# Paged attention with residual mixing: both seams between the stages rebuilt

## What was changed

The buffers of the split keys and queries, the mask and their semaphores move to what is shared by all blocks. During the last units of `project` ScalarE rounds the first four query heads and the keys of units 0 and 1, and VectorE takes the remainders after its last unit. The loads of the fresh rows are issued two units earlier and over four units. The scales of tile 0 are moved in `project`, four instructions in each of four units; the rest, two in each of units 4 to 11 of `attend`. The sums are inverted in place, eight columns at a time, once in each sequence, so that what is transposed at the end is already inverted and ScalarE copies it. The output is added in place.

```diff
 # project, sync
-                if v.static() and v.n() == NU - TILES + 3:
+                if v.static() and NU - TILES + 1 <= v.n() <= NU - TILES + 4:
+                    b, values = (v.n() - (NU - TILES + 1)) % 2, v.n() > NU - TILES + 2
                     sp.wait_ge(out_sent[0], 16 * ((NU - TILES) // 4 + 1))
...
 # project, scalar
+                if u.static() and u.n() == NU + 1:
+                    act.wait_ge(sh.q_in[0], 16)
+                    act.wait_ge(w_split, CHUNKS - 1)
+                    nc.scalar.copy(sh.q_hi[:, 0, :, :], group_queries(sh, 0, 0)).then_inc(sh.qhi_done, 1)
+                    act.wait_ge(sh.k_in[0], 16 * PLACES)
+                    for h in range(EARLY):
+                        nc.scalar.copy(key_part(sh.k_hi, Unit(0, h)), head_keys(sh, 0, h)).then_inc(sh.khi_done, 1)
...
 # project, vector
+                first_moves = NU - TILES + 2
+                if u.static() and first_moves <= u.n() < first_moves + BT:
+                    for r in range(R):
+                        move = move_scale(nc, sh, (u.n() - first_moves) * R + r, slice(0, 1))
+                    move.then_inc(sh.scale_moved, 1)
+                if u.static() and u.n() == first_moves + BT:
+                    dve.wait_ge(sh.scale_moved, BT)
+                    negate_scales(nc, sh, slice(0, BT * HK)).then_inc(sh.scale_moved, 1)
             run(dve, step, 0)
+            dve.wait_ge(sh.qhi_done, 1)
+            query_remainder(nc, sh, Unit(0, 0))
+            for h in range(EARLY):
+                dve.wait_ge(sh.khi_done, h + 1)
+                key_remainder(nc, sh, Unit(0, h))
...
 # attend, vector
-                if u.static() and u.n() == 1:
-                    move_scales()
-                if u.static() and u.n() == UNITS - 2:
-                    dve.wait_ge(rt_done, 1)
-                    nc.vector.reciprocal(late.r_rows[:, 0:P], TPf[0:S, P:2 * P]).then_inc(rec_done, 1)
+                w = u.back(4)
+                last = w.static() and w.n() >= UNITS - HK
+                if w.within(UNITS) and (w.slot(HK) == HK - 1 or last and w.slot(HK) == 0):
+                    first, many = (0, 1) if last and w.slot(HK) == 0 else (1, HK - 1) if last else (0, HK)
+                    sums = total[:, bass.ds(w.n(first - w.slot(HK)), many)]
+                    wait(dve, exp_done, w.n(1))
+                    nc.vector.reciprocal(sums, sums).then_inc(sum_inverted, 1)
...
+                if u.static() and 4 <= u.n() < 12:
+                    for i in range(2):
+                        move = move_scale(nc, sh, (u.n() - 4) * 2 + i, slice(1, TILES))
+                    move.then_inc(scale_moved, 1)
+                if u.static() and u.n() == 12:
+                    dve.wait_ge(scale_moved, BT + 1 + 8)
+                    negate_scales(nc, sh, slice(BT * HK, UNITS)).then_inc(scale_moved, 1)
...
-            dve.wait_ge(rt_done, 3)
-            nc.vector.reciprocal(late.r_rows[:, P:5 * P], SP_[0][0:S, 0, :]).then_inc(rec_done, 1)
-            nc.vector.reciprocal(late.r_rows[:, 5 * P:], SP_[0][0:S, 1, 0:3 * P]).then_inc(rec_done, 1)
             dve.wait_ge(o_evac, UNITS // GROUP - 1)
             dve.wait_ge(late.r_first, 16)
...
 # attend, tensor
                     if v.static() and v.n() == UNITS - 1:
+                        wait(pe, sum_inverted, B + 1)
                         turn_sums(SP_[0][0:S, 0, :], range(1, 5)).then_inc(rt_done, 1)
                         turn_sums(SP_[0][0:S, 1, 0:3 * P], range(5, HK)).then_inc(rt_done, 1)
...
 # attend, scalar
+                if v.static() and v.n() == UNITS - 1:
+                    act.wait_ge(rt_done, 3)
+                    nc.scalar.copy(late.r_rows[:, P:5 * P], SP_[0][0:S, 0, :]).then_inc(rec_done, 1)
+                    nc.scalar.copy(late.r_rows[:, 5 * P:], SP_[0][0:S, 1, 0:3 * P]).then_inc(rec_done, 1)
```

More of the change, by code:

```diff
@@ L38 @@
 GROUP = 4
-EVERY = 1
+EARLY = 2
 TOK = B * S
@@ L130, in __init__ @@
         self.w_lo = self.sb("wo_lo_even", [P, HID], F32R)
+        self.wo_raw = self.sb("wo_raw", [P, 2, R, HID])
         self.r_rows = self.sb("r_rows", [S, HK * P])
@@ L158, in __init__ @@
         self.o_raw = sb("o_raw", [P, 2, B, R * S])
-        self.wo_raw = sb("wo_raw", [P, 2, R, HID])
+        with nc.sbuf_tensor("w_raw", [P, 2, KC, NC_], F32) as w_raw:
+            self.w_raw = w_raw
+        self.k_hi = sb("k_hi", [P, 2, KEYS], F32R)
+        self.k_lo = sb("k_lo", [P, 2, KEYS], F32R)
+        self.q_hi = sb("q_hi", [P, 2, GROUP, P], F32R)
+        self.q_lo = sb("q_lo", [P, 2, GROUP, P], F32R)
+        self.seq_f = sb("seq_f", [P, B])
+        self.mask = sb("mask", [P, S + KEYS])
+        self.khi_done, self.klo_done = sem("khi_done"), sem("klo_done")
+        self.qhi_done, self.qlo_done = sem("qhi_done"), sem("qlo_done")
+        self.scale_moved, self.seq_cast, self.mask_zero = sem("scale_moved"), sem("seq_cast"), sem("mask_zero")
         self.attn_in, self.rows_done, self.row_set = sem("attn_in"), sem("rows_done"), sem("row_set")
@@ L211, in sums_buffer, with head_keys, key_part, group_queries @@
     return sh.k_raw[:, par, :, :].rearrange("p a c -> p (a c)")[:, 0:R * TOK].rearrange("p (r t) -> p r t", r=R)
+def head_keys(sh, par, h):
+    at = 1 - h % 2
+    return sh.k_raw[:, par, at:at + NPG, h * PSIZE:(h + 1) * PSIZE]
+def key_part(buf, u):
+    return buf[:, u.slot(2), :].rearrange("p (n c) -> p n c", c=PSIZE)
+def group_queries(sh, par, h):
+    return sh.q_raw[:, par, h * P:(h + GROUP) * P].rearrange("p (e c) -> p e c", c=P)
+def key_remainder(nc, sh, u):
+    par, h = (u.j // HK) % 2, u.j % HK
+    nc.vector.tensor_tensor(key_part(sh.k_lo, u), head_keys(sh, par, h), key_part(sh.k_hi, u).bitcast(F32), ALU.subtract).then_inc(sh.klo_done, 1)
+def query_remainder(nc, sh, g):
+    par, h, gs = (g.j // HK) % 2, g.j % HK, groups_slot(g)
+    nc.vector.tensor_tensor(sh.q_lo[:, gs, :, :], group_queries(sh, par, h), sh.q_hi[:, gs, :, :].bitcast(F32), ALU.subtract).then_inc(sh.qlo_done, 1)
+def move_scale(nc, sh, i, tiles):
+    bl, r = i // R, i % R
+    qs = sh.q_scale[:, :].rearrange("p (t b k) -> p t b k", b=BT, k=HK)
+    qr = sh.q_rs[:, :, :].rearrange("p t (k r) -> p t k r", r=R)
+    return nc.vector.tensor_scalar(qs[r * S:(r + 1) * S, tiles, bl, :], qr[bl * S:(bl + 1) * S, tiles, :, r], SCALE, None, ALU.mult)
+def negate_scales(nc, sh, units):
+    return nc.vector.tensor_scalar(sh.q_nscale[:, units], sh.q_scale[:, units], -1.0, None, ALU.mult)
 def groups_slot(u):
@@ L240, in project @@
         x_lo = sb("x_lo", [P, KC, TOK], F32R)
-        w_raw = sh.wo_raw
+        w_raw = sh.w_raw
         w_hi = sb("w_hi", [P, 2, KC, NC_], F32R)
@@ L372, in step @@
                 sp.dma_start(dst, src).then_inc(out_sent[o], 16)
-                if v.static() and v.n() == NU - TILES + 3:
+                if v.static() and NU - TILES + 1 <= v.n() <= NU - TILES + 4:
+                    b, values = (v.n() - (NU - TILES + 1)) % 2, v.n() > NU - TILES + 2
                     sp.wait_ge(out_sent[0], 16 * ((NU - TILES) // 4 + 1))
-                    for b in range(2):
+                    if values:
+                        load_fresh_v(nc, sh, v_f.rearrange("(b s) c -> b s c", s=S), b, b)
+                    else:
                         load_fresh(nc, sh, kq_f, b, b)
-                        load_fresh_v(nc, sh, v_f.rearrange("(b s) c -> b s c", s=S), b, b)
             run(sp, step, 2)
@@ L544, in _ @@
             nc.vector.tensor_copy(sh.v_row[:, :], page_f[:, :]).then_inc(sh.rows_done, 1)
+            nc.vector.tensor_copy(sh.seq_f[:, :], sh.seq_i[:, :]).then_inc(sh.seq_cast, 1)
+            nc.vector.memset(sh.mask[:, 0:S], 0.0)
+            nc.vector.memset(sh.mask[:, S + CACHED:], 0.0).then_inc(sh.mask_zero, 1)
             def rope_tables():
@@ L606, in attend @@
         v_fresh, q_raw = sh.v_fresh, sh.q_raw
[L607 to L612, removed]
+        k_hi, k_lo, q_hi, q_lo = sh.k_hi, sh.k_lo, sh.q_hi, sh.q_lo
+        seq_f, mask = sh.seq_f, sh.mask
         prob = sb("prob", [P, NS, KEYS])
@@ L629, in attend @@
         vf_in, q_in, o_sent = sh.vf_in, sh.q_in, sh.o_sent
-        scale_moved, first_split = sem("scale_moved"), sem("first_split")
-        khi_done, klo_done, qhi_done, qlo_done = sem("khi_done"), sem("klo_done"), sem("qhi_done"), sem("qlo_done")
+        scale_moved, first_split = sh.scale_moved, sem("first_split")
+        sum_inverted, first_row = sem("sum_inverted"), sem("first_row")
+        khi_done, klo_done, qhi_done, qlo_done = sh.khi_done, sh.klo_done, sh.qhi_done, sh.qlo_done
         s_done, mask_done, max_done, bias_done = sem("s_done"), sem("mask_done"), sem("max_done"), sem("bias_done")
@@ L661, in trips @@
             return u.per(TRIP, plus)
[L663 to L669, removed]
         def places(h):
             return slice(1 - h % 2, 1 - h % 2 + NPG)
[L675 to L682, removed]
         def halves(ap):
             return ap.rearrange("p (a c) -> p a c", a=2)
[L688 to L702, removed]
```

(74 more changed lines are left out.)

15 lines of the change are left out of this document (6 added, 9 removed).

## The program it belongs to

```python
B, S, HID = 32, 32, 512          # 32 sequences of 32 new tokens
D, HQ, HK = 128, 32, 8           # 32 query heads, 8 key heads (4 query heads share one)
q, k, v = x @ Wq.T, x @ Wk.T, x @ Wv.T
q, k = rope(rmsnorm(q, q_norm_w), pos), rope(rmsnorm(k, k_norm_w), pos)
kc, vc = k_cache[block_table], v_cache[block_table]      # 16 pages of 32 rows = 512 keys
scores = einsum('bqhd,bkhd->bhqk', q, concat(kc, k)) / sqrt(D)   # 544 keys, masked
probs = softmax(scores)
o = einsum('bhqk,bkhd->bqhd', probs, concat(vc, v))
x = x + o.reshape(B, S, HQ * D) @ Wo.T
x = x + einsum('bct,bcd->bdt', x, weights[condition])
```

## Baseline

| | us |
|---|---|
| median of 3 runs (lowest, highest) | 1155.88 (1154.87, 1156.74) |
| the profiled execution, its own time | 1156.33 |
| its span | 1154.0 |
| TensorE busy in the span | 1106.5 (96%) |
| VectorE busy in the span | 900.0 (78%) |
| first seam: last transpose of `project` starts on TensorE | 327.34 |
| first seam: first instructions of `attend` start on VectorE, GpSimd, SyncE | 330.34 to 330.38 |
| scores of unit 4 start | 345.83 |
| granted TensorE clock, 335 to 345, and 350 to 360 | 0.50, and 1.00 |
| second seam: last product of `attend` on TensorE, start and length | 957.98, 1.02 |
| ScalarE's last copy of `attend` (`o_out`), start and length | 959.04, 0.58 |
| SyncE's last issue of `attend` (store of `o_out`), start and length | 962.57, 0.55 |
| granted TensorE clock, 950 to 960, and 960 to 970 | 1.00, and 0.56 |
| start to start of matmuls of `finish`, at 967 us, and at 972 us | 0.43, and 0.23 |

### Its profile

The page is one execution under the profiler, slowest core; times in us unless marked ns, Lnnn a source line. Parts: engine busy times, 40 slices in busy tenths (PEclk is TensorE's granted clock), DMA queues, the critical chain, the costliest instruction groups (busy, mean ns, idle before and its releaser), DMA issues. The chain is left out here.

```text
span 1154.0 us, 26597 instructions
## 1 busy us (share of the span) xinstructions
PE 1106.5 (96%) x7128; PEld 976.0 (85%) x7128; DVE 900.0 (78%) x1734; ACT 642.9 (56%) x1433; POOL 673.4 (58%) x727
## 2 busy tenths in 40 slices
PE   7988999999959999999999999999999997999998
PEld 5866788888849999999999999999999996888885
DVE  6299988888878878787887788778877876777776
ACT  4344455555537777777777777777777771000000
POOL 0178898889957676767676767676767640000000
PEclk9999999999969999999999999999999998999999
DMA  6566333343266988888979798989798854687641
GB/s 239 202 181 170 109 120 119 119 140 100 83 182 231 306 271 304 272 310 269 304 257 323 261 309 262 315 263 310 265 309 265 302 186 166 216 265 250 208 155 73
DMA packets 204525, 259.35 MB, mean 225 GB/s; under 512 B 20036, under 2 KB 168004, under 8 KB 202053
## 3 DMA queue, kind: packets, MB, share of 16 engines
q1 hardware_dynamic: 184514, 191.61, 51.0%
q0 software_dynamic: 18432, 67.12, 17.0%
q10 hardware_dynamic: 1538, 0.13, 0.1%
HBM read 218.82 MB, written 39.98 MB: 224 GB/s over the span
## 5 line engine op out<-in xcount | busy, mean ns | idle before, releaser
L895 POOL TENSOR_SCALAR k_hi<-k_raw 128x544 fp32r<-128x544 f32 x256 | 186.4, 728 | 146.4 <-PE scores L780 142.2
L823 PE MATMUL outT<-pT,v_raw 128*128 128x128 f32 x2048 | 270.4, 275 | 0.0
L823 PEld LDWEIGHTS outT<-pT,v_raw 128*128 128x128 f32 x2048 | 248.8, 192 | 0.0
L966 DVE CUSTOM_DVE_ANT_0 prob<-scores,mask 128x544 f32<-128x544 f32 x256 | 184.4, 720 | 66.1 <-PE scores L780 52.1
L854 ACT ACTIVATE prob<-prob,nbias,q_scale 128x544 f32<-128x544 f32 x256 | 215.6, 842 | 13.5 <-DVE nbias L972 10.2
L978 DVE TENSOR_TENSOR k_lo<-k_raw,k_hi 128x544 fp32r<-128x544 f32 x256 | 202.0, 789 | 24.9 <-POOL k_hi L895 23.9
L181 POOL DMA_INDIRECT v_raw<-in_v_c,row_now x128 | 191.8, 1499 | 36.7 <-issue 23.7
L842 ACT COPY pT<-probsT 128x512 f32<-128x512 f32 x256 | 149.9, 586 | 110.7 <-PE probsT L798 105.3
L778 PE MATMUL scores<-k_hi,q_hi 128*128 128x272 f32 x512 | 190.3, 372 | 16.6 <-DVE k_lo L978 16.5
L491 POOL TENSOR_TENSOR o_raw<-o_raw,v_raw 128x256 f32<-128x256 f32 x160 | 142.4, 910 | 28.3 <-ACT o_raw L450 27.7
L798 PE MATMUL probsT<-ident,prob 128*128 128x128 f32 x1024 | 153.8, 273 | 0.4 <-ACT pT L842 0.4
(11 more groups left out here) (113 smaller groups left out, 1895.4 us busy)
## 6 DMA issues: line engine op xcount, KB each, us to landing
k_raw<-in_kT SPq DMA_DIRECT2D x512, 128.0 KB
kq_fresh<-o_raw SPq DMA_DIRECT2D x80, 256.0 KB, 2.3
q_raw<-kq_fresh SPq DMA_DIRECT2D x32, 512.0 KB, 6.6
k_raw<-r_sums SPq DMA_DIRECT2D x7, 2048.0 KB, 11.2
heads_out<-o_out SPq DMA_DIRECT2D x32, 384.0 KB, 2.9
o_raw<-heads_out SPq DMA_DIRECT2D x6, 2048.0 KB, 9.5
wo_raw<-in_w_all SPq DMA_DIRECT2D x11, 1024.0 KB, 5.9
k_raw<-kq_fresh SPq DMA_DIRECT2D x64, 128.0 KB
```

Of the source, the lines that this page charges most:

```text
L823: mm = nc.tensor.matmul(out, v_raw[:, par, c, hd], pT[:, w.slot(2), c * P:(c + 1) * P], start=(c == 0 and w.slot(GROUP) == 0), stop=False, ...
L895: nc.gpsimd.tensor_scalar(split_out(k_hi, u), head_keys(par, h), 1.0, 1.0, ALU.mult, ALU.mult).then_inc(khi_done, 1)
L966: nc.vector.tensor_tensor_reduce(halves(prob[:, p4, :]), scores(v), halves(mask[:, places(h).start * S:places(h).start * S + KEYS]), 1.0, ...
```

## A guess before measuring

TensorE was taken to bound the kernel nearly everywhere (1106.5 us busy of 1154.0), except at two seams. 1155.9 - 7 (first seam) - 7 (second seam) + 1 (between them) = 1143 us, 8 times in 10 between 1138.5 and 1148.5.

## On the chip

New time over old: 0.9893, so faster.

| | before | after |
|---|---|---|
| median, us (lowest to highest) | 1155.38 (1154.56 to 1156.74), 4 runs | 1142.88 (1142.35 to 1144.62), 4 runs |
| ratio, 95% interval | | 0.9893 (0.9882 to 0.9905) |
| the profiled execution, its own time and its span | 1156.33, 1154.0 | 1142.35, 1140.5 |
| last product of the projections starts | 323.06 | 321.41 |
| last transposes of `project` start | 327.34 | 328.07 |

The change makes the kernel 1.07% faster, 12.4 us of 1155.4. Both seams are shorter. The stretches that give time back are visible too: the last transposes of the projections come later than before, though the products in front of them ended 1.65 us earlier, and between units 0 and 17 of attention the lead shrinks from 7.0 to 5.4 us. From there to the last unit nothing is lost.

What follows compares the result with a forecast made beforehand.

Steps and rivals of the forecast that it cites:

- Both seams: The two places where TensorE stands idle: from the projections into attention, and from attention into `finish`; 7 us forecast from each.
- both mechanisms: Early splitting lets scores start when attention's block opens; inversions no longer hold that block open at its end; 7 us each.
- the second seam: End of attention to `finish`: without 5.83 us of inversions `finish` starts 5 us earlier; the clock adds 2; -7 us.
- The clock: First 13 matmuls of `finish`: with 1.5 us idle the clock probably stays up; -2.5 us, counted at 2.
- the first seam: Start of attention: TensorE's waits of 5.80 and 3.52 us for key remainders; 7.8 us gained, 1 given back, -7.
- the saving I walked through at half clock: Units 0 to 3 of attention, 1.6 us of scores each: scores of unit 4 at about 338, 7.8 us less.
- the moves come back as about 0.5 us in each of eight units on VectorE; I give back 1 us: In attention, scale moves cost VectorE about 0.5 us in eight units, while TensorE needs some 2.2 a unit; 1 us back.
- the small inversions between the seams: 32 small inversions join VectorE's work during attention; remainder waits there are only about 7 us, so slack; +1 us.
- the strongest way to the other side: Inversions waiting for exponentials delay VectorE 0.5 us in 32 sequences: 16 us back, 1158 us; slower by over 0.2%: chance 0.03.

## Looking back

### Why the time came out as predicted, and which terms were wrong

The forecast was 1143 us with a range of 1138.5 to 1148.5; 1142.88 us were measured. The direction and both mechanisms were right. That the sum came out so close was partly luck, because errors cancelled: 7 us for each seam less 1 us between them were forecast; measured were 6.6 us for the second seam, 4.1 us for the first, about 1.6 us outside both, and nothing lost between them.

**The main cause of the measured 12.4 us is the second seam.** With only the inversions put back behind the transposes the kernel took 1149.92 us instead of 1142.88, so moving them was worth 6.6 us by the ratios to the kernel before, and 7.5 us by the two traces. VectorE had inverted the transposed sums in 3.35 and 2.48 us at the very end of attention, and all engines waited for it. Inverted ahead of the transpose, eight columns at a time, the same work takes 0.2 us a sequence and TensorE waits for none of it. The distance from the last product of attention to the first of the output projection fell from 7.55 to 2.46 us: 5.1 us, where I had forecast 5 from ScalarE's last copy and SyncE's store. The rest is the clock.

**The clock was forecast rightly.** TensorE's granted clock fell from 1.00 to 0.50 (1.2 of 2.4 GHz) when the engine stood idle for 6.53 us, and the next 13 matmuls took 5.68 us; after an idle time of 1.44 us it stayed at 1.00, and they took 3.07 us, 2.6 us less (2.5 forecast, 2 counted). In two other kernels whose TensorE stood idle as long, the changed one with the inversions put back and the one before with shifted buffers, the same 13 took 5.49 and 5.24 us, so the clock was worth 2.2 to 2.6 us. With the long wait left in and TensorE kept busy through it by 46 matmuls that nobody reads, the clock stayed at 1.00 and the 13 took 3.04 us. So the idle time lowers the clock, not the opening of a block. This agrees with what the Trainium skill says in "TensorE: Matmul & The Clock Gate", section "What's actually happening", that activity releases the throttle. In the first seam the clock fell in both kernels: it was 0.50 from 326.4 to 346.8 us before and from 325.7 to 339.3 after, and the saving I walked through at half clock stood on that.

**The first seam: the gain was right, the price was not.** I forecast a gain of 7.8 us up to the scores of unit 4 and let the scores start as soon as the block opens, and they did: 330.80 us instead of 334.25, with an idle time of 1.62 us that ends with the opening. The scores of unit 4 came at 338.85 us, where I had said about 338, but 1.65 us of that lead were there before the seam began, for the reason told under the gain outside the seams. Without the early split the kernel took 1145.95 us, 3 us more, and the first scores started at 334.81. What remains of the gain, mostly the moves that no longer stand ahead of the remainders, was not measured alone. What failed is the step "the moves come back as about 0.5 us in each of eight units on VectorE; I give back 1 us". It held for attention, where leaving the 16 moves out saved 1.25 us at unit 17 (1141.48 us in all). But I counted nothing for the 16 moves that went into the last projections. With those left out the kernel took 1139.98 us, 2.9 us less than 1142.88, and its first scores started 2.2 us earlier. With both prices, 2.9 and 1.25 us, added to the 4.1 us that the seam was worth, the gain is about 8 us, close to the 7.8 forecast. VectorE had 7.60 us of work in the 10 us from 310 to 320 before and 9.45 after. The stretch had room for some of it, since TensorE was busy throughout, but the debt fell due behind the last product: TensorE waited 3.03 and 2.01 us for the last two transposes instead of 0.29 and 2.51. What would have warned me is the kernel before in that stretch: VectorE 76% busy and GpSimd 92%, with little room on either.

**Between the seams nothing was lost.** I added 1 us for the small inversions between the seams, and named a loss of 16 us as the strongest way to the other side, should each hold up VectorE by waiting for its exponential. From unit 18 to unit 255 the lead over the kernel before went from 5.4 to 5.7 us. An inversion took 0.20 us. Of the 33, VectorE waited for its exponential before the last one alone (3.66 us, at the end of attention, where TensorE did not need it yet); the others ran at once, as this one:

```profile
354.44 0.20 DVE L965 RECIPROCAL total<-total 128x8 f32<-128x8 f32 x1
354.56 0.67 DVE L977 CUSTOM_DVE_ANT_0 prob<-scores,mask 128x544 f32<-128x544 f32 x1
```

**A gain outside the seams was not in the forecast at all.** The new shared buffers push the projections' split inputs and weights 2944 bytes further in each partition, and the projection matmuls then follow each other 0.2276 us apart instead of 0.2298. The kernel before with just that shift took 1154.15 us against 1155.90, a ratio that is worth 1.6 us. Without this run I would have put that gain down to a seam.

The parts, 6.6 + 4.1 + 1.6 us, make 12.3 of the 12.4 us measured. Each of the ratios behind the two seams is known to about 2 us either way, so the split rests on the traces as much as on the times. The traces before and after divide their 13.5 us in the same order: 1.65 us ahead of the last product of the projections, 4.0 more up to the exponential of the last unit, and 7.9 from there to the end; what they show beyond the times lies mostly in the last part.

### What to carry to other kernels

Before a block ends, ask of each step on the last chain whether it can be done on its input instead of its output: here it went from 5.83 us on 32 partitions at the end to 0.2 us on 128 partitions in each sequence, off the chain. A wait removed from TensorE can be worth more than its length, when a shorter idle time keeps the clock up: here 5.1 us of waiting and 2.2 to 2.6 us of slow matmuls. Work moved ahead of a seam is free only where the engine that gets it has room and is not the one that the last steps before the seam wait for: 16 moves of 0.16 us became 5.6 us beside GpSimd's work and cost 2.9 us. And when a change adds or moves buffers, compare the stretches it doesn't touch; they can shift by a tenth of a per cent on their own.

### What the runs showed of the hardware that I had not expected

Small VectorE instructions can wait for GpSimd's. This is what the trace says of the moves in the projection of the changed kernel (ns, least/median/greatest), and the timeline of four of them with the operation beside them:

```profile
L259 DVE TENSOR_SCALAR q_scale<-q_rs x16: 152/166/731, 309.7 to 322.7; 32x8 f32<-32x8 f32 x16
```

```profile
317.25 1.67 DVE L259 TENSOR_SCALAR q_scale<-q_rs 32x8 f32<-32x8 f32 x4
317.27 1.44 POOL L552 TENSOR_TENSOR o_raw<-o_raw,v_raw 128x256 f32<-128x256 f32 x2
```

The first four moves, and the operation of GpSimd that ran as they began:

```profile
309.00 1.00 POOL L560 TENSOR_TENSOR q_rs<-ms,minus_half 128x4 f32<-128x4 f32 x1
309.68 0.70 DVE L259 TENSOR_SCALAR q_scale<-q_rs 32x8 f32<-32x8 f32 x4
```

One move alone takes 0.16 us. Of the four from 317.25 the second and third took 0.62 and 0.68 us and ended with the two GpSimd operations, to within 0.03 us. All 16 took 5.6 us (I had expected 6.7 us, reading it from two groups of four; in the first group a move took 0.15 to 0.18 us), a mean of 0.35 us, more than the 0.25 us of a move seven times as wide in attention. The Trainium skill, "SBUF — State Buffer", section "Who interferes with whom", describes this as an exclusive lock of a port pair that the two engines share, held for a whole instruction, so that the other waits rather than slows down. The trace agrees for the 128x256 operations: the moves last as long as what is left of GpSimd's instruction. It does not show it for GpSimd's 128x4 operation: the first move of all lies wholly inside its 1.00 us and took 0.15 us.

The distance of matmuls depends on where their operands lie in SBUF: 0.2298 or 0.2275 us for the same instructions, without and with a shift of 2944 bytes a partition. Which operand and which address bits matter was not tried.

The return of the clock in the first seam comes at different times in kernels that do the same there: the scores of attention ran at full clock from 335.2 and 335.3 us in the two runs that had the first seam changed and the old second one, and from 339.4 us in the changed kernel. The exponential of unit 4 came at 343.35, 343.77 and 343.23 us all the same. TensorE's time at the lower clock was time that it otherwise spent waiting: up to 344 us it waited 2.4 and 2.3 us for VectorE's key remainders in those two runs, and 0.9 us in the changed kernel.
